# Conv attention, linear attention and a merged feed-forward on one core: moving two SBUF copies from the DMA queue to ScalarE, and reordering a softmax stage

## The chip, the cores and the metric

The kernel runs on one core of a Trainium2 chip. The metric is the device time of one execution in microseconds (us); the time before is the median of three runs, and one profiled execution is read beside it. TensorE is PE in the rows (PEld is its weight load), VectorE is DVE, ScalarE is ACT, GpSimd is POOL, and SyncE is SP; SPq is what SP issues to its DMA queue.

## The reference, cut to what matters

There are four batches of 1024 tokens with 256 channels. Each batch passes a softmax attention with 32 features, a layer norm, a linear ("flow") attention with 8 heads, and a second layer norm; the feed-forward part then merges expert weights by gates that are averages over the tokens.

```python
theta = xf @ W_theta + b_theta
phi = xf @ W_phi + b_phi
g = xf @ W_g + b_g
attn = softmax(theta @ phi.T)
x = x + (attn @ g) @ W_out + b_out
...
q, k, v = split(ln(x) @ W_qkv.T)           # sigmoid on q and k
sink_incoming = 1 / ((q + EPS) . (sum_n k + EPS) + EPS)
source_outgoing = 1 / ((k + EPS) . (sum_n q + EPS) + EPS)
conserved_sink = (q + EPS) . (sum_n k * source_outgoing + EPS) + EPS
conserved_source = clip((k + EPS) . (sum_n q * sink_incoming + EPS) + EPS)
kv = k.T @ (v * softmax(conserved_source) * N)
x = x + ((q @ kv) * sink_incoming * sigmoid(conserved_sink)) @ W_proj.T + b_proj
...
g = mean_n(relu(ln(x) @ gfc1.T + b) @ gfc2.T + b)     # gates
h = relu(ln(x) @ (W1 + g.tv_W1).T + b1m);  out = h @ (W2 + g.tv_W2).T + b2m
```

## The kernel before, in words

Every engine has its own program, written out by hand, and the engines meet at semaphores. A batch has two parts. Part one (called `one`, with batch number n) is the softmax attention; part two (`two`, batch number b) is the first layer norm's product with W_qkv, the flow attention, the second layer norm and the gate product. They overlap: a step runs part two of batch b together with part one of batch b + 1, and it also prepares the transposed input and the projections of batch b + 2 (`ahead`, batch number f). The prologue step has part one of batch 0 and the projections of batch 1; then come steps with (b, n, f) = (0, 1, 2) and (1, 2, 3) in a loop, then (2, 3, none), then (3, none, none). The merge of the expert weights and the feed-forward part follow, and the change does not touch them.

Products of full precision are built from split operands. The scores multiply a stack of three blocks of 32 rows: theta rounded, theta rounded again, and the residue of theta, against phi's residue, phi rounded and phi rounded again. So each of `theta_stack` and `phi_stack` needs one block twice. ACT's `projection` (line 450) writes, for each half of 512 tokens, three pieces out of PSUM with the bias added (line 455): g, theta, phi. The last two raise `stack_hi`. DVE makes the residues (lines 710 to 717), waiting for one `stack_hi` each. SP's `copy_stacks` (line 292) waits for all four and issues two DMAs from SBUF to SBUF, 128 KB each, into the block beside. In SP's program (lines 297 to 309) it stands ahead of loads of t2. PE waits for `stack_hi` ahead of the transposes that open a step (line 1316), and for `stack_lo` and `stack_copied` ahead of the first score matmul (lines 1195 and 1196).

Where the pieces stand in ACT's program: in the prologue step, `projection(f, 0)`, then the square root of the first layer norm of batch n (`layer_std`, line 441), then `projection(f, 1)` (lines 539 to 541). In the loop, `projection(f, 0)` stands between the second norm's root and the rounding of that norm's transposes (`round_transposed`), and `projection(f, 1)` behind the rounding (lines 555 to 558). After them ACT runs four gate pieces (line 565), and between the second and the third of these the root for the first norm of batch n (line 563).

The softmax stage of a step runs the scores transposed, takes exponentials on ACT (line 518, 16 of them, u = 0 to 15), and adds them up in pairs on DVE (`sum_numerators`, seven sums m = 1 to 7, line 761). PE follows with the weighted values in four groups (`weighted_values`, line 1213); group k waits for exponential 4k + 4. PE's score matmul u waits for exponential u - 2. Into this are woven the steps of the flow attention of batch b: PE transposes q and k by chunks of 128 columns (line 1270), ACT and DVE copy each chunk out and sum it on the way (`transposed_qk`: ACT line 462, DVE line 662). The partner sums (line 669) need all chunks. Then come the head dots on PE (line 1279), their copies by DVE (line 685) and ACT (line 469), transposes by token, the reciprocals (line 813), weighted sums on PE (line 1347), a masked product (line 819), sums over columns (line 1353), the partner product (line 679), and the head dots again. Which of these goes after which score matmul is fixed by `softmax_block` (line 1203) with the table at line 1358; where DVE's sums stand among its other instructions is written out in lines 806 to 832.

## Time and profile before

| what | us |
|---|---|
| median of three runs | 641.97 |
| lowest and highest | 638.53, 644.51 |
| the profiled execution | 638.53 |
| its span, first to last instruction | 636.8 |

All rows below come from that one execution, so a sum over them is made against 638.53 and its span of 636.8, not against the median. A row of the timeline gives the start in us from the span's start, the time taken, the engine, the source line, the operation, what it writes and reads with the shapes, how many instructions are merged in the row, and in brackets how long the engine was idle before it and which instruction released it.

### The profile page before, as it was taken

What the parts mean: (1) busy time and instruction counts of PE and PEld (TensorE: products, weight loads), DVE (VectorE), ACT (ScalarE), POOL (GpSimd) and SP (SyncE); (2) the same over time, 40 slices, a digit from 0 to 9 for tenths busy, and PEclk for the clock granted to TensorE, in tenths of its full rate; (3) what the DMA queues carried; (4) which work ended last, traced back from release to release, by engine and by line L of the source; (5) the groups of instructions that cost most, each with busy time, mean ns of one, the idle gap of its engine ahead of it and who ended that gap; (6) DMA issues with size and microseconds to landing.
All of it is one profiled execution on the core that took longest, in us unless ns stands there. A gap on an engine that the chain in (4) does not pass through costs nothing.

```text
span 636.8 us, 10312 instructions
## 1 busy us (share of the span) xinstructions
PE 581.8 (91%) x3708; PEld 475.2 (75%) x3708; DVE 439.6 (69%) x1085; ACT 273.4 (43%) x502; POOL 109.1 (17%) x108
## 2 busy tenths in 40 slices
PE   4897989989899898988987789999999999999994
PEld 2545865858658586576856689998998898898994
DVE  3777666886768867698036656965578778778747
ACT  4166473374733747325544300004444444444541
POOL 4201300014000140002000000004540440441400
PEclk9588999999999999998999889997999999999997
DMA  5603100120000000000600068820000000000001
GB/s 173 222 2 105 44 1 2 67 83 0 0 0 0 16 1 1 1 1 12 256 2 0 2 234 296 290 104 2 1 1 34 15 19 33 3 30 33 0 34 66
DMA packets 11686, 34.79 MB, mean 55 GB/s; under 512 B 2140, under 2 KB 4863, under 8 KB 10632
## 3 DMA queue, kind: packets, MB, share of 16 engines
q1 hardware_dynamic: 10552, 34.16, 15.4%
q8 instruction: 19, 0.31, 0.2%
q10 hardware_dynamic: 1104, 0.23, 0.2%
q14 instruction: 11, 0.09, 0.0%
HBM read 29.14 MB, written 4.19 MB: 52 GB/s over the span
## 4 chain that ended last, share of the span: by engine, by line
PE 72%; DVE 12%; ACT 4%; issue 3%; DVEq 0%; ACTq 0%; POOL 0%
PE ps L1172 27%; PE ps L1480 11%; PE ps L1456 9%; PE ps L1415 4%; PE ps L1162 2%; PE ps L1279 2%; PE ps L1213 2%; PE ps L1200 2%; PE ps L1222 2%; DVE res L1020 1%; DVE qk L856 1%; PE ps L1270 1%; PE ps L1347 1%; DVE q_t L705 1%; PE ps L1465 1%
## 5 line engine op out<-in xcount | busy, mean ns | idle before, releaser
L1079 DVE TENSOR_TENSOR h_lo<-h_f,h_hi 128x512 fp32r<-128x512 f32 x64 | 46.1, 720 | 51.9 <-ACT h_f L590 51.9
L587 ACT ACTIVATE h_hi<-ps,b_now 128x512 fp32r<-128x512 f32 x64 | 44.1, 689 | 84.6 <-PE ps L1172 84.5
L1480 PE MATMUL ps<-w_lo,h_hi 128*128 128x256 f32 x256 | 72.4, 283 | 0.0
L1480 PE MATMUL ps<-w_hi,h_lo 128*128 128x256 f32 x256 | 72.4, 283 | 0.0
L1480 PE MATMUL ps<-w_hi,h_hi 128*128 128x256 f32 x256 | 72.3, 282 | 0.1
L409 POOL TENSOR_TENSOR xb<-xc,b_now 128x256 f32<-128x256 f32 x32 | 36.1, 1158 | 167.7 <-DVE xc L933 98.7
L1456 PE MATMUL ps<-gate_pick,tv_ring 128*128 128x128 f32 x512 | 59.1, 280 | 0.9 <-DVE idle L920 0.9
L1456 PEld LDWEIGHTS ps<-gate_pick,tv_ring 128*128 128x128 f32 x512 | 58.9, 196 | 0.9 <-DVE idle L920 0.9
L1172 PE MATMUL ps<-xc_hi,w_hi 128*128 128x512 f32 x128 | 53.3, 416 | 2.4 <-DVE xc_lo L983 2.3
L723 DVE TENSOR_REDUCE neg_halves<-ps 128x1 f32<-128x512 f32 x64 | 40.0, 685 | 22.2 <-PE ps L1200 22.2
L1480 PEld LDWEIGHTS ps<-w_hi,h_hi 128*128 128x128 f32 x256 | 48.9, 191 | 3.3 <-issue 0.5
L1172 PE MATMUL ps<-xc_lo,w_hi 128*128 128x512 f32 x128 | 51.2, 400 | 0.0
L1172 PE MATMUL ps<-xc_hi,w_lo 128*128 128x512 f32 x128 | 50.8, 397 | 0.0
L1480 PEld LDWEIGHTS ps<-w_lo,h_hi 128*128 128x128 f32 x256 | 48.9, 191 | 2.5
L1480 PEld LDWEIGHTS ps<-w_hi,h_lo 128*128 128x128 f32 x256 | 48.9, 191 | 0.0
L967 DVE TENSOR_TENSOR w_merged<-ps,w_t 128x512 f32 x32 | 35.5, 1127 | 18.5 <-PE ps L1456 18.5
L400 POOL TENSOR_TENSOR idle_pool<-eps_ln 128x1 f32<-128x1 f32 x4 | 1.1, 275 | 272.8 <-ACT val L565 272.8
L1172 PE MATMUL ps<-w_qkv_hi,xn_hi 128*128 128x256 f32 (+1 forms) x128 | 44.8, 350 | 0.3 <-DVE xn_lo L649 0.3
L590 ACT ACTIVATE h_f<-ps,b_now 128x512 f32<-128x512 f32 x64 | 43.6, 682 | 0.0
L1172 PE MATMUL ps<-w_qkv_hi,xn_lo 128*128 128x256 f32 (+1 forms) x128 | 43.4, 339 | 0.0
L1172 PE MATMUL ps<-w_qkv_lo,xn_hi 128*128 128x256 f32 (+1 forms) x128 | 43.3, 338 | 0.0
L575 ACT ACTIVATE xc_hi<-ps 128x512 fp32r<-128x512 f32 x16 | 9.5, 598 | 62.2 <-PE ps L1465 62.2
(217 smaller groups left out, 1259.4 us busy)
## 6 DMA issues: line engine op xcount, KB each, us to landing
tv_ring<-in_L_ffn_tv_W_dram SPq DMA_DIRECT2D x16, 1024.0 KB, 4.9
xin<-in_x_dram SPq DMA_DIRECT2D x4, 1024.0 KB, 4.9
t<-in_x_dram SPq DMA_DIRECT2D x4, 1024.0 KB, 5.1
out_dram<-res SPq DMA_DIRECT2D x7, 512.0 KB, 2.7
w_rows<-in_L_ffn_W_dram SPq DMA_DIRECT2D x2, 1024.0 KB
stage<-in_L_attn_W_qkv_dram SPq DMA_DIRECT2D x1, 768.0 KB
theta_stack<-theta_stack SPq DMA_DIRECT2D x4, 128.0 KB, 2.3
phi_stack<-phi_stack SPq DMA_DIRECT2D x4, 128.0 KB, 2.4
```

The lines of the kernel that those rows point to most:

```text
L409: nc.gpsimd.tensor_tensor(xb[:, half * HT + i, :], xc[:, i, :], b2_now[:, half, :], ALU.add)
L587: nc.scalar.activation(h_hi[:, j, :], ps[:, j % 2, :], ACT.Relu, bias=b1_now[:, half, j:j + 1])
L590: nc.scalar.activation(h_f32[:, j % 2, :], ps[:, j % 2, :], ACT.Relu, bias=b1_now[:, half, j:j + 1]).then_inc(h_act, 1)
L723: nc.vector.tensor_reduce(neg_halves[:, u // 2, u % 2:u % 2 + 1], ps[:, u % 3, :], AX.X, ALU.max, negate=True).then_inc(max_done, 1)
L967: nc.vector.tensor_tensor(dst, src, base.unsqueeze(2).broadcast_to([P, 4, B, 32]), ALU.add).then_inc(bank_free, 1)
L1079: nc.vector.tensor_tensor(h_lo[:, j, :], h_f32[:, j % 2, :], h_hi[:, j, :].bitcast(F32), ALU.subtract).then_inc(h_split, 1)
L1162: last = tr(ps[:, banks[n], i * P:(i + 1) * P], src[:, half * HT + i, c * P:(c + 1) * P], ident[:])
L1172: last = mm(dst, w, m, start=(i == 0), stop=(i == len(terms) - 1))
L1200: mm(ps[:, u % 3, :], theta_stack[0:MAXROW, t * P:(t + 1) * P], phi_stack[0:MAXROW, half * HALF:(half + 1) * HALF], start=True, stop=True) ...
L1415: last = mm(ps[:, 4 + t % 4, 0:C], q_t[:, c, t * P:(t + 1) * P], kv_proj[:, c, :], start=(c == 0), stop=(c == CC - 1))
L1456: last = mm(ps[:, 2 * k + g, i * P:(i + 1) * P], rows, gate_pick[:, s].rearrange("p b r -> p (b r)"), start=(s == 0), stop=(s == 1))
L1480: last = mm(ps[:, 4 + 2 * half + i // 2, (i % 2) * C:(i % 2 + 1) * C], hs[:, j, tok], ws[:, j, :], start=(j == 0 and k == 0 and i % 2 == 0 ...
```

## The change

The two DMAs per batch and their semaphore are taken out. ACT writes the doubled blocks itself: `projection` has five pieces for each half instead of three, and `stack_hi` counts eight per batch. In the loop the first half's pieces are divided: three ahead of the rounding, two behind it, ahead of the second half's five. The waits for `stack_hi` follow the new count. Chunk 1 of the second half of q and k goes from DVE to ACT. DVE's sums of numerators move to earlier places among the handovers. PE's groups of weighted values move from the odd to the even m, one earlier each; the last group stays.

```diff
-        T_ACT = 5
+        T_ACT = 6
...
-            def copy_stacks(n):
-                sp.wait_ge(stack_hi, 4 * n + 4)
-                for stack, rows, copy in ((theta_stack, THETA_ROWS, PHI_ROWS), (phi_stack, PHI_ROWS, G_ROWS)):
-                    sp.dma_start(stack[copy, :].bitcast(F32), stack[rows, :].bitcast(F32)).then_inc(stack_copied, 16)
-
-            copy_stacks(0)
             for b in range(B):
...
-                if b > 1:
-                    copy_stacks(b - 1)
                 sp.dma_start(t2[:, b], x_tok[b]).then_inc(t_loaded, 16)
...
-            copy_stacks(B - 1)
...
-            def projection(n, i):
+            def projection(n, i, pieces=range(5)):
...
-                for rows, dst in ((G_ROWS, g_t), (THETA_ROWS, theta_stack), (PHI_ROWS, phi_stack)):
-                    ins = nc.scalar.activation(dst[rows, half], ps[rows, i, :], ACT.Identity, bias=bias_tpg[rows, 0:1])
+                for k in pieces:
+                    rows, to, dst = ((G_ROWS, G_ROWS, g_t), (THETA_ROWS, THETA_ROWS, theta_stack),
+                                     (THETA_ROWS, PHI_ROWS, theta_stack), (PHI_ROWS, PHI_ROWS, phi_stack),
+                                     (PHI_ROWS, G_ROWS, phi_stack))[k]
+                    ins = nc.scalar.activation(dst[to, half], ps[rows, i, :], ACT.Identity, bias=bias_tpg[rows, 0:1])
...
                 if two:
-                    transposed_qk(b, 1, 0)
+                    for g in range(2):
+                        transposed_qk(b, 1, g)
...
                     if ahead:
-                        projection(f, 0)
+                        projection(f, 0, range(3))
                     round_transposed(xn_hi, xn2_t_ready, xn2_hi, 4, b)
                     if ahead:
+                        projection(f, 0, range(3, 5))
                         projection(f, 1)
...
-                dve.wait_ge(qkt_dve, b * 3 + 3)
+                dve.wait_ge(qkt_dve, b * 2 + 2)
...
-                    dve.wait_ge(stack_hi, n * 4 + i + 1)
+                    dve.wait_ge(stack_hi, n * 8 + 2 * i + 2)
...
-                    for g in range(1, CHUNKS):
+                    for g in range(2, CHUNKS):
                         transposed_qk(b, g)
                     partner_sums(b)
+                    if one:
+                        sum_numerators(n, [1])
                     transposed_dots(b, 0)
                     if one:
-                        sum_numerators(n, [1])
+                        sum_numerators(n, [2])
                     dve.wait_ge(dots_tok, b * 2 + 1)
...
                     if one:
-                        sum_numerators(n, [2])
-
+                        sum_numerators(n, [3])
                     dve.wait_ge(wsum_ready, b + 1)
...
                     if one:
-                        sum_numerators(n, [3])
+                        sum_numerators(n, [4])
                     partner_weighted(b)
                     if one:
-                        sum_numerators(n, [4, 5])
+                        sum_numerators(n, [5])
                     transposed_dots(b, 1)
...
                     pe.wait_ge(stack_lo, n * 4 + 4)
-                    pe.wait_ge(stack_copied, n * 32 + 32)
...
                     if m in between:
                         between[m]()
-                    if m >= 3 and m % 2:
+                    if m >= 2 and m % 2 == 0:
                         weighted_values(m // 2 - 1)
...
                 if one:
-                    pe.wait_ge(stack_hi, n * 4 + 4)
+                    pe.wait_ge(stack_hi, n * 8 + 8)
```

## Rows read from the trace of the kernel before

**Rows 1.** The page: part 1 (busy us, share, instructions), part 4 (the chain).

```profile
PE 581.8 (91%) x3708; PEld 475.2 (75%) x3708; DVE 439.6 (69%) x1085; ACT 273.4 (43%) x502; POOL 109.1 (17%) x108
...
PE 72%; DVE 12%; ACT 4%; issue 3%; DVEq 0%; ACTq 0%; POOL 0%
```

**Rows 2.** One source line, 455: engine, operation, tile, duration min/median/max in ns.

```profile
L455 ACT ACTIVATE phi_stack<-ps,bias_tpg x8: 680/680/683, 13.0 to 215.2; 32x512 fp32r<-32x512 f32 x8
```

**Rows 3.** Timeline of the first batch, PE and DVE.

```profile
15.83 1.02 PE L1189 MATMUL ps<-ident,g_t 32*128 32x32 f32 x8 [2.61 <-ACT phi_stack L455]
...
18.97 1.62 PE L1200 MATMUL ps<-phi_stack,theta_stack 96*128 96x512 f32 x3 [2.12 <-DMA phi_stack<-phi_stack]
19.77 0.69 DVE L723 TENSOR_REDUCE neg_halves<-ps 128x1 f32<-128x512 f32 x1 [2.45 <-PE ps L1200]
```

**Rows 4.** Timeline of the end of the prologue.

```profile
57.98 2.67 DVE L705 TENSOR_SCALAR xn<-t,mean_var,rstd 128x256 f32<-128x256 f32 x8
58.43 0.68 ACT L455 ACTIVATE theta_stack<-ps,bias_tpg 32x512 fp32r<-32x512 f32 x1
59.13 0.68 ACT L455 ACTIVATE phi_stack<-ps,bias_tpg 32x512 fp32r<-32x512 f32 x1
...
60.04 3.47 PE L1162 MATMUL ps<-ident,xn 128*128 128x128 f32 x16 [4.34 <-DVE xn L705]
```

**Rows 5.** Timeline of the look-ahead of the first loop step.

```profile
137.19 0.54 DVE L654 BATCH_NORM_AGGREGATE mean_var<-stats 128x2 f32<-128x6 f32 x7
...
137.81 0.69 ACT L565 ACTIVATE val<-ps,gfc_bias 128x512 f32<-128x512 f32 x1 [0.43 <-PE ps L1172]
...
138.49 0.29 ACT L441 ACTIVATE std<-mean_var,eps_ln 128x8 f32<-128x8 f32 x1
...
140.49 0.76 PE L1162 MATMUL ps<-ident,xn 128*128 128x128 f32 x5
```

**Rows 6.** Timeline of the softmax stage of the first loop step.

```profile
87.67 0.68 ACT L462 ACTIVATE qk_t<-ps,eps_flow 128x512 f32<-128x512 f32 x1
...
88.46 1.28 ACT L518 ACT_TABLE_LOAD   x1
...
90.83 1.92 PE L1279 MATMUL ps<-qk_t,partner 128*32 128x512 f32 x16
...
91.97 0.69 DVE L685 TENSOR_SCALAR dots_t<-ps 128x512 f32<-128x512 f32 x1 [1.64 <-PE ps L1279]
92.58 1.22 DVE L761 TENSOR_TENSOR x_t<-numer 128x1024 f32<-128x1024 f32 x1
...
93.41 2.23 ACT L518 ACTIVATE q_t<-ps 128x512 f32<-128x512 f32 x4
...
94.33 0.96 DVE L813 RECIPROCAL sink_source<-ps 128x128 f32<-128x128 f32 x1 [0.54 <-PE ps L1288]
...
95.34 1.92 PE L1347 MATMUL ps<-qk,sink_source 128*32 128x512 f32 x16 [0.59 <-DVE sink_source L813]
...
97.34 0.69 DVE L819 TENSOR_TENSOR weighted<-ps,head_pick 128x512 f32<-128x512 f32 x1 [0.97 <-PE ps L1347]
...
99.61 0.18 DVE L679 SCALAR_TENSOR_TENSOR partner<-ps,blockdiag 128x16 f32<-128x16 f32 x1 [0.45 <-PE ps L1353]
...
100.08 1.92 PE L1279 MATMUL ps<-qk_t,partner 128*32 128x512 f32 x16
...
105.52 1.06 PE L1213 MATMUL ps<-q_t,g_tok 128*32 128x512 f32 x8
```

**Rows 7.** Timeline of the last batch's transposed chunks, DVE.

```profile
321.69 0.69 DVE L662 TENSOR_SCALAR_CACHE_REDUCE qk_t<-ps 128x512 f32<-128x512 f32 x1
```

**Rows 8.** Windows, softmax stage: stretch, us, busy PE, PEld, DVE, ACT, POOL, then granted clock.

```profile
86.20:107.50 21.30, 19.40 (x143) 9.63 (x142) 14.96 (x21) 13.58 (x26) 0.00 (x0) 1.00 0.01 2
```

**Rows 9.** Windows, PE alone: stretch, its us, busy (count), granted clock, DMA share.

```profile
60.30:63.70 3.40, 3.40 (x19) 0.50 0.72 186
335.90:341.50 5.60, 3.36 (x28) 1.00 0.00 0
```

More of the change, by code:

```diff
@@ L201, in hybrid_kernel @@
             sem, ["masks_made", "consts_made", "wt_ready", "wt_hi", "wt_lo", "w_out_loaded"])
-        (xt_ready, xt_act, xt_dve, proj_ready, stack_hi, stack_copied, stack_lo, gt_ready, g_ready, scores_ready, max_done,
+        (xt_ready, xt_act, xt_dve, proj_ready, stack_hi, stack_lo, gt_ready, g_ready, scores_ready, max_done,
          max_split, max_t_ready, max_rows, st_ready, exp_done, summed, av_ready, ao_ready, x_biased, wout_ready, x1_done) = map(sem, [
-            "xt_ready", "xt_act", "xt_dve", "proj_ready", "stack_hi", "stack_copied", "stack_lo", "gt_ready", "g_ready",
+            "xt_ready", "xt_act", "xt_dve", "proj_ready", "stack_hi", "stack_lo", "gt_ready", "g_ready",
             "scores_ready", "max_done", "max_split", "max_t_ready", "max_rows", "st_ready", "exp_done", "summed",
```

## The prediction

> **What bounds the kernel now.** I read the page first. TensorE (PE) is busy for 581.8 of 636.8 us, and the chain of work that ended last lies on PE for 72% and on VectorE (DVE) for 12% [rows 1]. That mean hides two regimes. From about 368 us on, in the merge and the feed-forward part, PE works almost without a gap and the change touches nothing. Everything touched lies before that, where four batches pass through a ladder of short steps that PE, DVE and ScalarE (ACT) hand to each other. There a step costs what it adds to the handover that ends last. So I read that part with the timeline, engine by engine, at five places: the first batch, the end of the prologue, the look-ahead after the second layer norm, the softmax stage, and the last batch. The waits in brackets tell who is late.
>
> **Part 1, the copies move from the SP queue to ACT.** Eight SBUF-to-SBUF copies go; each batch gets four more ACT pieces (theta and phi, two halves). A piece of that line takes 0.68 us whatever it writes, and successive pieces start 0.70 us apart [rows 2, 4], so a batch pays 4 x 0.70 = 2.8 us of ACT time. What that does differs by place.
>
> *First batch.* PE's g transposes wait for the last piece and start at 15.83; the scores then wait 2.12 us for the copy and start at 18.97 [rows 3]. That wait goes. In its place the transposes start 2.8 later, at 18.63, end 1.02 later, at 19.65, and the scores follow. That is 0.7 us later than now, not 2 us earlier; what is late next is ACT. The residues (the last would end 0.75 after the last piece, at 19.4) are not. VectorE's first maximum is its own bound: it could start at 20.1, after the copy of g, instead of 19.77, so the cost lies between +0.4 and +0.7. I take +0.7, the distance of the PE rows.
>
> *End of the prologue, second batch.* The first half's two extra pieces stand in front of the square root that the first layer norm needs, the second half's two in front of the wait at line 1316 that opens the next step. Now the last piece starts at 59.13 and ends at 59.81, and PE starts its transposes at 60.04, after 4.34 us of idle time [rows 4]; the row names the normalisation as the releaser, but its first four of eight tiles, all that this transpose needs, are done some 1.4 us after 57.98, so the semaphore of the pieces came last. All four pieces count: +2.8. If the normalisation bound it instead, only the two pieces ahead of the root would count, +1.4. I take +2.8.
>
> *Look-ahead, third and fourth batch.* Two of the four pieces fall behind the rounding of the second norm's transposes, as do the other half's two. They delay ACT's gate pieces: the second starts at 137.81 after 0.43 us of waiting, and behind it the root for the next first norm at 138.49 [rows 5]. The added 2.8 eat that wait and push the rest, so the root starts near 140.9, 2.4 later. Its input is complete at 137.7 (137.19 and 0.54), so the root is late for ACT's order alone. DVE's normalisation and PE's transposes (140.49) follow it directly: +2.4 for each of two batches. Hidden completely it would be 0, unhidden 2.8.
>
> The other queues get looser: SP issues the loads of t2 earlier, and what waits for them (POOL's bias) is not on the path. Eight transfers of 128 KB fewer free DMA time that nothing waits for.
>
> One page would make the pieces cheaper. Here they start 0.70 apart and last 0.68: no overlap [rows 2, 4]. The Trainium skill, page "ScalarE: Activation LUTs", section "What ACT_TABLE_LOAD costs", says that ACTIVATEs back to back overlap by about 93 ns; with its formula for a pointer bias, 512 columns would come every 0.61 us. An estimate by that page is 0.35 less per batch, about 1.4 less in all; the row decides.
>
> **Part 2, one transposed chunk goes from DVE to ACT.** In the softmax stage of the second to fourth batch, the head dots (90.83) are queued on PE behind the fourth score matmul, which by the code waits for the first exponential; partner sums that are ready sooner gain nothing there. On ACT the new pass follows the one at 87.67 and pushes the table load for the exponentials from 88.46 to 89.1 [rows 6]: +0.7 (by its 0.68). The first exponential and the head dots slip by as much. In the last batch there are no exponentials; DVE's three passes run back to back, the third from 321.69, and the sums follow [rows 7]. With two, the last can start at the end of PE's transposes: -0.3 (bounds -0.6 and 0).
>
> **Part 3, the order on DVE and PE in the softmax stage.** I follow the ladder with all exponentials 0.7 late [rows 6]. The dots pass (91.97) could run at 92.67. But the first sum now stands in front of it; its four exponentials are done at 92.5 (89.1, the load's 1.28, four at 0.5), it takes 1.22, and the pass starts at 93.7: +1.7. The reciprocal (94.33) now stands behind the second sum, whose two exponentials open the group at 93.41, so 0.7 later and by 95.2; the sum ends at 96.4: +2.0. The weighted sums on PE (95.34) go with it, to 97.4. The third sum fits into DVE's wait for them. Its mask product (97.34) goes to 99.35. There a moved pair of weighted values (1.06 on PE, the row at 105.52) has left the way of the columns, worth up to that; but the fourth sum needs two exponentials whose score matmuls follow the weighted sums (97.4 and 1.8), so they end at 100.6, and it holds DVE until 101.8, so the partner product (99.61) comes at 101.8, +2.2. Before the second head dots PE now also runs a moved pair: 100.08 becomes 102.6, +2.5. After them no pair stands between the dots and the next scores any more, which gives back 0.5. So the last pair, which waits for the last exponential, starts at 107.5 instead of 105.52: +2.0 per stage. From below: PE is busy for 19.40 of the 21.30 us of this stage [rows 8], so filling all its gaps could win 1.9. From above: the late table and four sums uncovered, 0.7 + 4 x 1.2 = 5.5. I take +2.0, which is the ladder by its rows. The first batch's stage is only softmax: the pairs there move inside a stretch in which PE has no gap, 0 (bounds 0 and +1).
>
> **Sum.** 0.7 + 2.8 + 2 x 2.4 + 3 x 2.0 - 0.3 = 14.0 us. Against the profiled execution (638.53 us, span 636.8) that is 652.5. The median of the runs shown is 641.97, 3.4 above it, and the change is the same on it: 656.0. I forecast that.
>
> **Rivals.**
> *The sums fit.* If DVE finishes each moved sum before the handover it stands in front of, a stage pays the late table alone, 0.7 instead of 2.0: 14.0 - 3.9 = 10.1, so 652.1. For it: DVE waits 1.64 and 0.54 us at two of these places [rows 6]. Against it: a sum (1.22) waits for exponentials that come no earlier than the handover.
> *ACT's pieces in the look-ahead are covered:* 14.0 - 4.8 = 9.2, 651.2. Against it: the root waits for nothing but ACT. With both, 5.3, 647.3.
> *PE's queue is the bound (not slower).* PE is busy for 91% of the stage. If the handovers matter less than this, the pairs that move into PE's gaps win up to 1.9 a stage: 8.0 for the rest of the sum minus 5.7 is 2.3, 644.3. It decides from a stage that gets 0.5 us shorter, since then the whole is below 6.4 us. Against it: the gaps exist because PE waits for DVE, and three of four sums lengthen that wait.
> *The clock falls.* After PE's idle 4.34 us the granted clock was at 0.50 for 60.30 to 63.70; after 2.2 us without work up to 338.1 it stayed at 1.00 (5.60 us from 335.90, 3.36 of them busy) [rows 9]. The look-ahead gap grows from almost nothing to about 2.5 us, between these, and the one at 60 us to 7 us. A low stretch of 3.4 us costs at most 1.7; three new ones make 19.1, 661.1. The Trainium skill, page "TensorE: Matmul & The Clock Gate", section "Why this matters for your kernels", speaks for this rival: it warns that idle gaps between bursts of matmuls bring the lower rate back. By that rule the trace agrees at 60 us.
>
> **How the numbers follow.** The forecast has 0.49, with a range of its own of 651 to 660. The sums fit: 0.17. Look-ahead covered: 0.07; both: 0.05. PE's queue: 0.10. The clock: 0.12. The range from 646 to 662 leaves out only PE's queue and stray cases. A measurement of this kernel can tell about 1% (6.4 us) from no change. Slower by more: 0.84, the forecast, the clock, the two single rivals and a little of the rest. Within it: 0.12, from "both" and most of PE's queue. Faster: 0.04, PE's queue with cheaper pieces.
>
> **What would show it.** ACT has ten pieces per batch at 0.70 us. In the first batch the scores start near 19.6 with no wait for a DMA. The transposes near 60 us start near 62.8; in the look-ahead the root starts 2.4 later in its place, and PE idles about 2.5 us before the transposes. The stage from the transposes to the last pair takes about 23.3 instead of 21.3 us, with DVE's sums directly ahead of the dots pass, the reciprocal and the partner product. I am wrong if the stage does not lengthen, or if PE's wait before the first norm's transposes stays below 1 us.

## The result, and the profile after

The changed kernel takes 659.0 us (median of four runs, 656.74 to 662.0) against 640.25 for the kernel before on the same chip (638.22 to 644.51). The ratio is 1.0287, with an interval from 1.0215 to 1.0359: slower by 18.75 us between the medians. The profiled execution took 660.71 us with a span of 659.0; that is 22.2 above the profiled execution of before, which was one of the quickest of its kernel. The tables below compare these two executions, so they add up to 22.2.

Two rows of the page of the changed kernel answer to [rows 1].

```profile
PE 591.7 (90%) x3708; PEld 479.5 (73%) x3708; DVE 437.9 (66%) x1077; ACT 287.1 (44%) x526; POOL 109.4 (17%) x108
...
PE 74%; DVE 11%; ACT 9%; issue 4%; DMA 1%; DVEq 0%; ACTq 0%; POOL 0%
```

ScalarE has 24 instructions and 13.7 us more (287.1 against 273.4), and VectorE has one chunk per batch less. The row that tells most is the chain: ScalarE's share of it rises from 4% to 9%. PE is busy for 9.9 us more although it runs the same 3708 matmuls. Equal work that takes longer points to the clock.

The pieces are as forecast [rows 2]: the row of the changed line has 16 of them where there were 8, at the same median.

```profile
L448 ACT ACTIVATE phi_stack<-ps,bias_tpg x16: 679/681/684, 14.1 to 234.4; 32x512 fp32r<-32x512 f32 x16
```

In the first batch, PE's g transposes and the scores follow each other, and no wait for a DMA stands between them [rows 3]; the timeline of PE and VectorE:

```profile
19.04 1.06 PE L1186 MATMUL ps<-ident,g_t 32*128 32x32 f32 x8 [5.43 <-ACT phi_stack L448]
20.03 4.76 PE L1196 MATMUL ps<-phi_stack,theta_stack 96*128 96x512 f32 x8
...
20.86 3.68 DVE L718 TENSOR_REDUCE neg_halves<-ps 128x1 f32<-128x512 f32 x6 [0.30 <-PE ps L1196]
```

The scores are 1.06 late; 0.41 of it is the start of the execution itself, so 0.65 is the change. At the end of the prologue [rows 4] the order in time is the root, the normalisation, the last two pieces, and then PE's transposes:

```profile
63.43 0.30 ACT L431 ACTIVATE std<-mean_var,eps_ln 128x8 f32<-128x8 f32 x1
...
64.00 2.67 DVE L700 TENSOR_SCALAR xn<-t,mean_var,rstd 128x256 f32<-128x256 f32 x8
...
65.85 1.39 ACT L448 ACTIVATE phi_stack<-ps,bias_tpg 32x512 fp32r<-32x512 f32 x2
...
67.47 3.67 PE L1159 MATMUL ps<-ident,xn 128*128 128x128 f32 x16 [7.16 <-ACT phi_stack L448]
```

Four tiles of the normalisation are done some 1.4 us after 64.00, but the last piece ends at 67.24, and PE starts 0.23 behind it, after 7.16 us of idle time with the piece as the releaser. In the look-ahead [rows 5] the statistics are complete at 148.06, and the root comes at 151.11, directly behind the second gate piece:

```profile
147.52 0.54 DVE L649 BATCH_NORM_AGGREGATE mean_var<-stats 128x2 f32<-128x6 f32 x7
...
150.45 0.68 ACT L560 ACTIVATE val<-ps,gfc_bias 128x512 f32<-128x512 f32 x1
...
151.11 0.30 ACT L431 ACTIVATE std<-mean_var,eps_ln 128x8 f32<-128x8 f32 x1
...
153.12 3.31 PE L1159 MATMUL ps<-ident,xn 128*128 128x128 f32 x16 [2.20 <-DVE xn L700]
...
157.21 0.50 PE L1169 MATMUL ps<-w_qkv_hi,xn_hi 128*128 128x512 f32 x1
```

All of part two stands 10.34 later here than before, so the root is 151.11 - 138.49 - 10.34 = 2.28 late by ScalarE's order. PE's transposes are late by the same, and they have an idle gap of 2.20 us ahead of them that was not there. The softmax stage, in the order of its ladder [rows 6]; all of it starts 7.77 later than before:

```profile
96.91 1.28 ACT L512 ACT_TABLE_LOAD   x1
...
99.28 1.92 PE L1275 MATMUL ps<-qk_t,partner 128*32 128x512 f32 x16
...
100.30 1.22 DVE L756 TENSOR_TENSOR x_t<-numer 128x1024 f32<-128x1024 f32 x1 [2.20 <-ACT numer L512]
...
101.45 0.68 DVE L680 TENSOR_SCALAR dots_t<-ps 128x512 f32<-128x512 f32 x1
103.06 1.22 DVE L756 TENSOR_TENSOR x_t<-q_t,x_t 128x1024 f32<-128x1024 f32 x1 [0.93 <-ACT q_t L512]
104.20 0.95 DVE L810 RECIPROCAL sink_source<-ps 128x128 f32<-128x128 f32 x1
...
105.21 1.92 PE L1343 MATMUL ps<-qk,sink_source 128*32 128x512 f32 x16 [0.27 <-DVE sink_source L810]
...
107.20 0.69 DVE L816 TENSOR_TENSOR weighted<-ps,head_pick 128x512 f32<-128x512 f32 x1
108.89 1.22 DVE L756 TENSOR_TENSOR x_t<-numer,x_t 128x1024 f32<-128x1024 f32 x1 [1.00 <-ACT numer L512]
110.04 0.17 DVE L674 SCALAR_TENSOR_TENSOR partner<-ps,blockdiag 128x16 f32<-128x16 f32 x1
...
110.59 1.92 PE L1275 MATMUL ps<-qk_t,partner 128*32 128x512 f32 x16
...
115.86 1.06 PE L1209 MATMUL ps<-q_t,g_tok 128*32 128x512 f32 x8 [1.02 <-ACT q_t L512]
```

Less 7.77, the steps stand at 91.5 (head dots), 93.7 (dots pass), 96.4 (reciprocal), 97.4 (weighted sums), 99.4 (masked product), 102.3 (partner product) and 102.8 (second head dots); the prediction had 91.5, 93.7, 96.4, 97.4, 99.35, 101.8 and 102.6. The last pair is at 108.1 instead of the 107.5 forecast. Each sum stands directly ahead of the step that it delays, and the first, the second and the fourth wait for ScalarE first (2.20, 0.93 and 1.00 us). The third (at 105.94, not shown) stands ahead of the masked product. The window of the stage, which answers to [rows 8], is 23.87 us instead of 21.30 (columns as there):

```profile
93.97:117.84 23.87, 20.44 (x143) 9.30 (x142) 14.40 (x19) 14.26 (x28) 0.00 (x0) 1.00 0.01 2
```

Windows of PE alone show the clock, as in [rows 9]; the columns are the stretch, its us, PE's busy time and count, the granted clock, the DMA share and GB/s:

```profile
47.60:54.50 6.90, 6.89 (x44) 0.75 0.00 0
55.45:60.31 4.86, 4.86 (x9) 0.74 0.69 248
67.47:71.20 3.73, 3.73 (x17) 0.50 0.00 0
150.92:153.12 2.20, 0.00 (x1) 1.00 0.00 0
153.12:157.20 4.08, 4.08 (x24) 0.58 0.00 0
357.74:360.02 2.28, 0.00 (x0) 1.00 0.00 0
360.02:364.10 4.08, 4.08 (x35) 1.00 0.00 0
```

The two levels of the clock, 1.2 and 2.4 GHz, are 0.50 and 1.00 here. The clock is low for parts of the products with W_out and of the projections of the prologue, where it was at 1.00 before, and behind both look-ahead gaps (the second, 2.29 us before 238.53, is like the first). Behind the gap of 2.28 us in the last batch it is not low, just as it was not there before.

### The profile page after: what moved, and what is told of

Its sections match the earlier page's. It is cut to its first block, busy times and chain, and to the rows that moved or that the text cites. A ratio compares the mean times of both kernels' runs of the same rounds, so it can differ in the third digit from the quotient of the medians.

```text
span 659.0 us, 10308 instructions
## 1 busy us (share of the span) xinstructions
PE 591.7 (90%) x3708; PEld 479.5 (73%) x3708; DVE 437.9 (66%) x1077; ACT 287.1 (44%) x526; POOL 109.4 (17%) x108
## 4 chain that ended last, share of the span: by engine, by line
PE 74%; DVE 11%; ACT 9%; issue 4%; DMA 1%; DVEq 0%; ACTq 0%; POOL 0%
PE ps L1169 25%; PE ps L1476 11%; PE ps L1452 9%; PE ps L1411 4%; PE ps L1159 4%; PE ps L1196 3%; PE ps L1275 2%; PE ps L1209 2%; PE ps L1218 2%; ACT phi_stack L448 2%; PE ps L1232 1%; DVE res L1017 1%; PE ps L1266 1%; DVE qk L853 1%; ACT theta_stack L448 1%
## 5 line engine op out<-in xcount | busy, mean ns | idle before, releaser
L399 POOL TENSOR_TENSOR xb<-xc,b_now 128x256 f32<-128x256 f32 x32 | 36.1, 1156 | 167.9 <-DVE xc L930 98.7
```

Source lines behind the costliest of these rows:

```text
L399: nc.gpsimd.tensor_tensor(xb[:, half * HT + i, :], xc[:, i, :], b2_now[:, half, :], ALU.add)
```

## Where the 22 us come from

Each number is a difference of start times of one PE milestone between the two profiles; what the clock took is read where the same matmuls last longer.

| place | forecast | path | clock |
|---|---|---|---|
| first batch, up to the scores | 0.7 | 0.65 | 0 |
| first batch, softmax stage | 0 | 0.2 | 2.2 |
| end of prologue | 2.8 | 2.8 | 1.5 |
| two look-aheads | 4.8 | 4.6 | 2.3 |
| three softmax stages | 6.0 | 7.6 | 0 |
| last batch | -0.3 | -0.4 | 0 |
| sum | 14.0 | 15.45 | 6.0 |

In the first batch's stage the clock took 0.3 of one pair of weighted values and 1.9 of the products behind it. With 0.4 for the start that is 21.85; the rest of 0.3 arises in the feed-forward part, which is the same in both. So the clock took more than the whole path missed. The theories to tell apart: every term of the path holds and the clock comes on top (mine); the moved sums or the pairs do something else than the ladder says; the pieces are late for another reason than ScalarE's order.

## The experiments: one part at a time

**The copies on ScalarE alone.** The pieces, their counts and their division in the look-ahead; chunk, sums and pairs as before.

```diff
-            copy_stacks(0)
...
-                for rows, dst in ((G_ROWS, g_t), (THETA_ROWS, theta_stack), (PHI_ROWS, phi_stack)):
+                for k in pieces:
...
-                        projection(f, 0)
+                        projection(f, 0, range(3))
                     round_transposed(xn_hi, xn2_t_ready, xn2_hi, 4, b)
                     if ahead:
+                        projection(f, 0, range(3, 5))
                         projection(f, 1)
```

> The kernel before with part 1 alone: ACT writes the doubled blocks, no copies by DMA; chunk 1, DVE's sums and PE's pairs stay as before. Path theory (each part costs what it adds at the handover that ends last): scores of the first batch +0.7 to +1.1, first-norm transposes of the second batch +2.8 more, of the third and fourth +2.3 each more and 1.2 each for a clock that falls in the longer gap, softmax stage unchanged at 21.3 us; together +11. Rival, the clock is most of it: the falls near 47 and 55 us are here too and add about 3, so +14. Rival, ACT's pieces are covered: below +4.

Measured: 649.44 against 641.0, ratio 1.0146 [1.0105, 1.0186]. Scores +1.19 (0.5 of it the start), prologue +2.8 more, look-aheads +2.27 and +2.28, stages 0. That is 8.4 us by the medians, against the 11 expected with a fall of the clock behind each gap. The clock, in the same columns, around the two look-ahead gaps and behind the gap of 2.28 us in the last batch (346.73 to 349.01):

```profile
144.00:151.00 7.00, 4.62 (x33) 1.00 0.00 0
226.00:233.00 7.00, 4.73 (x28) 0.76 0.00 0
349.01:353.00 3.99, 3.99 (x18) 0.50 0.00 0
```

In the look-aheads it fell behind a gap of 2.27 us and not behind one of 2.18; that one fall took 1.2 us. In the last batch it fell behind the gap behind which it stays at 1.00 in the kernel before and in the changed kernel. The path terms stand, and whether a gap of this size brings a fall isn't decided by its length alone.

**The chunk alone.**

```diff
-        T_ACT = 5
+        T_ACT = 6
...
-                    transposed_qk(b, 1, 0)
+                    for g in range(2):
+                        transposed_qk(b, 1, g)
```

> The kernel before with part 2 alone: chunk 1 of the second half goes from DVE to ACT. Path theory: the table load for the exponentials comes 0.7 later in three stages, the last batch gains 0.3; together +1.7, each of the three stages 22.0 instead of 21.3 us. Rival, DVE's load is the bound: stages shorter, -1 to -2.

Measured: 642.85, ratio 1.0032 [1.0007, 1.0056]; each stage +0.66, the late table load. As expected.

**The sums alone.** VectorE's first five sums in their new places, the rest as before.

```diff
                     partner_sums(b)
+                    if one:
+                        sum_numerators(n, [1])
                     transposed_dots(b, 0)
                     if one:
-                        sum_numerators(n, [1])
+                        sum_numerators(n, [2])
...
```

> The kernel before with DVE's sums of numerators at the earlier places alone. Path theory: without the late table the dots pass comes 1.1 later, the reciprocal 1.4, the partner product about 2.6, the last pair of weighted values about 2.2; together +6.6. Rival, the sums fit into DVE's waits: within 1 of no change. Rival, the late table is what makes them collide: +2 or less.

Measured: 645.87, ratio 1.0118 [1.0055, 1.018]; the stages +2.62, +2.60 and +2.33. The direction is right, the size is 0.1 to 0.4 a stage more than the 2.2 expected.

**The pairs alone.**

```diff
-                    if m >= 3 and m % 2:
+                    if m >= 2 and m % 2 == 0:
```

> The kernel before with PE's groups of weighted values on the even m alone. Path theory: the first pair goes into the gap before the weighted sums, the second delays the second head dots by 0.4 and frees the scores behind them; a stage changes by -0.5 to +0.2, three stages -1.5 to +0.6. In the first batch no change, unless the clock falls behind the denser stretch: then the output products near 46 us and the projections near 54 us run at the lower clock, +1 to +3. Rival, PE's queue is the bound: -2 per stage, -5 together.

Measured: 644.35, ratio 1.0073 [1.005, 1.0096]; every stage +1.0, the first batch's too (there a stretch at the low clock is part of it, in which one pair took 1.94 instead of 1.06; the run with the chunk alone, with the old pairs, has that stretch too and is 0.5 longer). A miss: I had thought the pairs neutral or a gain.

## The experiments: the softmax stage within the change

The parts alone give 0.66 + 2.6 + 1.0 = 4.3 per stage, the change has 2.57. So at least two parts share something.

**The pairs back.** The changed kernel with the pairs on odd m again.

```diff
-                    if m >= 2 and m % 2 == 0:
+                    if m >= 3 and m % 2:
```

> The changed kernel with PE's pairs of weighted values back on the odd m; all else of the change stays. e4 showed the early pairs alone at +1.0 per stage. Theory that the parts add up: each stage loses 1.0 less, 1.6 over the kernel before instead of 2.6, and the first batch's stage too; about -4 against the changed kernel. Rival, the sums' lateness hides the pairs or lives from them: a stage stays at 2.6 or comes to 3.3 (0.7 and 2.6), so the early pairs give back 0 to 0.7; 0 to +2 against the changed kernel. If the low clock at 48 to 58 us came from the denser first stage, it goes here, -3; if it is a matter of where the stretches of the clock happen to fall, it may come or not.

Measured: 665.66 against 640.76, ratio 1.0397 [1.0354, 1.044]. The first stage is 3.27 longer than before, which is 0.66 + 2.6; it is the only one of the three without a low stretch of the clock. So within the change the early pairs give back 0.7, where alone they cost 1.0. The theory that the parts add up is out. In the first batch the 0.5 of the pairs and the two low stretches near 47.7 and 54.6 are gone; the total is worse all the same, because the clock was low in other places (the second stage +4.93, the third about +6.3).

**The sums back.** The changed kernel with the sums in their old places.

```diff
                     partner_sums(b)
-                    if one:
-                        sum_numerators(n, [1])
                     transposed_dots(b, 0)
                     if one:
-                        sum_numerators(n, [2])
+                        sum_numerators(n, [1])
...
```

> The changed kernel with VectorE's sums back in their old places: copies on ScalarE, the chunk on ScalarE and the early pairs stay. If the parts of the softmax stage add up as they did alone (chunk +0.67, early pairs +1.0), each of the three stages is 1.7 us longer than before, instead of 2.57 with the sums moved too; the sums then cost 0.9 within the change against 2.6 alone. Rival: the sums are what the stage pays (2.6 in the kernel before), and without them the early pairs fill gaps, so the stage is at most 0.7 longer than before, the late table alone, and the total falls by 5.6 us. The first batch's stage keeps its +0.5 by either, and the look-aheads their +2.3.

Measured: 660.34 against 639.82, ratio 1.0315 [1.0279, 1.0352]. The stages are +1.68, +1.67 and +1.67, which is 0.66 + 1.0; the rival's 0.7 is out. Why the pair costs here shows in the timeline:

```profile
108.12 1.06 PE L1207 MATMUL ps<-q_t,g_tok 128*32 128x512 f32 x8
...
108.23 0.18 DVE L674 SCALAR_TENSOR_TENSOR partner<-ps,blockdiag 128x16 f32<-128x16 f32 x1
...
109.12 0.73 PE L1216 MATMUL ps<-theta_stack,phi_stack 112*128 112x512 f32 x2
109.78 1.92 PE L1273 MATMUL ps<-qk_t,partner 128*32 128x512 f32 x16
```

The partner product is done at 108.41, but PE is in the early pair until the score matmuls at 109.12, and the second head dots start at 109.78, 1.37 behind the product; before it was 100.08 - 99.79 = 0.29 [rows 6]. In the changed kernel the same pair runs while VectorE is still in the fourth sum, and the dots start 0.38 behind the product. So pair and sum stand side by side there, and the pair costs little. That the early pairs even give back 0.7 shows in the run with the pairs back: a pair stands there between the weighted sums and the score matmuls that feed the fourth sum, and this sum and the partner product come 0.85 us later in their stage than in the changed kernel. With the sums back, the stages are 0.8 to 0.9 shorter than in the changed kernel, but the median did not fall (660.34 against 659.0): the low stretch behind the first look-ahead was 6.8 us long instead of 3.4, and the low stretches of the prologue were those of the changed kernel.

**The second sum behind the reciprocal.** The changed kernel with one sum put back.

```diff
                     if one:
-                        sum_numerators(n, [2])
...
-                        sum_numerators(n, [3])
+                        sum_numerators(n, [2, 3])
                     dve.wait_ge(wsum_ready, b + 1)
```

> The changed kernel with the second of VectorE's sums put behind the reciprocal, as before the change; all else stays. By my ladder the reciprocal was 2.0 us late because this sum stood in front of it: it waits for two exponentials and then takes 1.22. So the reciprocal and the weighted sums on PE come 1.1 us earlier in their stage, the masked product some 0.7 earlier (the third sum then ends later), and the stage is 0.7 to 1.1 shorter: 1.5 to 1.9 longer than before instead of 2.57. Rival: the last pair follows the chain of exponentials, whose score matmuls stand on PE behind the same steps; then the reciprocal comes earlier and the stage is 2.57 all the same. Total: 2 to 3 us less than the changed kernel by the first, the same by the second; the clock's falls may shift by as much.

Measured: 661.5 against 639.82, ratio 1.0332 [1.0284, 1.038]; the stages +2.43, +2.43 and +2.34. VectorE in the first loop step's stage, from the timeline:

```profile
103.14 0.96 DVE L808 RECIPROCAL sink_source<-ps 128x128 f32<-128x128 f32 x1 [1.19 <-PE ps L1282]
104.02 1.16 DVE L756 TENSOR_TENSOR x_t<-q_t,x_t 128x1024 f32<-128x1024 f32 x1
105.77 1.23 DVE L756 TENSOR_TENSOR x_t<-q_t,x_t 128x1024 f32<-128x1024 f32 x1 [0.59 <-ACT q_t L512]
106.91 0.69 DVE L814 TENSOR_TENSOR weighted<-ps,head_pick 128x512 f32<-128x512 f32 x1
```

This execution's stage starts 0.16 earlier than the changed kernel's, so the reciprocal (104.20 there) is 0.9 earlier by its own, but the masked product (107.20 there) only 0.13: the third sum now holds it, since it still waits for its exponentials (0.59 here, 0.79 in the changed kernel). My expected 0.7 to 1.1 is a miss: the stage is shorter by 0.13 or 0.14, because the next sum takes over the delay. The rival was nearly right (2.43 where it had 2.57): what paces the third sum is the exponentials, whose score matmuls stand on PE behind the early pair.

## The experiments: where the pieces wait

**Pieces in ScalarE's idle time.** Part one, with PE's first projection drawn ahead of the last attention products, and a half's pieces ahead of the second norm's root, where ScalarE had 6.96 us of idle time.

```diff
+                        if ahead and t in (2, 3):
+                            ...
                     if ahead:
-                        for i in range(2):
-                            projection(f, i)
+                        projection(f, 1)
...
                         next_transposed(f, 0, range(4))
+                        nc.scalar.activation(warm[:], eps_ln[:], ACT.Sqrt)
+                        projection(f, 0)
                     layer_std(std, mean_var, mv2_ready, std2_ready, b + 1)
...
```

> Part 1 alone as in e1, with ACT's pieces of the third and fourth batch moved into ACT's idle time: PE makes the first half's projection between the attention products, ACT writes that half's five pieces before the second norm's root (with a root on a spare column ahead, so that the table is there), three of the second half's behind the root and two behind the rounding. The same ten pieces are written. Theory, the place of the pieces is the price and not ACT's time: the two look-aheads cost 0 (at most 0.3) instead of 2.3 and the 1.2 of the clock; the second batch still +2.8 and the first +0.7 to +1.1; together +4, against +8.4 in e1. Rival, ACT's time itself is the price: as e1. Rival, PE's attention products are slowed by the projection between them: +1 per look-ahead.

Measured: 646.32 against 640.76, ratio 1.0121 [1.0074, 1.0168]. The look-ahead costs 1.73 in the first loop step and 1.8 in the second, instead of 2.28, and behind the first norm's gaps the clock did not fall. One low stretch came at 218.3, behind the second norm's gap of the second step; it took less than 0.1. ScalarE and PE from the second norm's root to the first norm's transposes, in the timeline:

```profile
135.31 0.30 ACT L432 ACTIVATE std<-mean_var,eps_ln 128x8 f32<-128x8 f32 x1 [1.91 <-DVE mean_var L650]
...
137.32 1.09 PE L1158 MATMUL ps<-ident,q_t 128*128 128x128 f32 x8 [2.27 <-DVE q_t L701]
...
144.41 0.29 ACT L432 ACTIVATE std<-mean_var,eps_ln 128x8 f32<-128x8 f32 x1
...
146.41 1.09 PE L1158 MATMUL ps<-ident,xn 128*128 128x128 f32 x8
```

The first norm's root at 144.41 is 5.92 later than before, and so are the second norm's transposes at 137.32: between the two nothing is lost any more. So it was ScalarE's order that made the root late. The expected 0 to 0.3 is a miss, and the rival of a delay by the projection (1 us) was nearer. The 1.73 comes from my own edit, ahead of all this: half of PE's projection now stands in front of attention products that the second norm needs, and PE waits 2.27 us for the normalisation behind them, which it did for 0.55 before. The projection had been hiding that wait.

**PE's wait for the pieces put later.** Part one alone, with the wait for `stack_hi` ahead of the third of the four groups of the first norm's transposes.

```diff
-                if one:
-                    pe.wait_ge(stack_hi, n * 8 + 8)
                 if two:
-                    transposes(xn1, xn1_ready, TILES, xn1_t_ready, range(4, 8), b, free=gh_done)
+                    transposes(xn1, xn1_ready, TILES, xn1_t_ready, range(4, 8), b, free=gh_done,
+                               late=(stack_hi, n * 8 + 8) if one else None)
```

> The copies on ScalarE alone, and PE's wait for the eight pieces moved from the opening of the step to the third of the four groups of transposes of the first norm. With the wait at the opening, the distance from the first batch's scores to these transposes grew by 2.8 us (four pieces), and I said that the semaphore of the pieces was last there. If that is so, the transposes now follow the normalisation, which only the two pieces ahead of the root delay: its first four tiles were done some 0.7 before PE started, so the distance grows by 1.4 - 0.7 = 0.7 instead of 2.8, and the first product with W_qkv comes at about 4.45 - 2 = 2.5 us later than before instead of 4.45. Rival: the root's lateness is the bound all along; then the distance still grows by 1.4 or more. Second rival: the rounding of these transposes stands behind the pieces in ScalarE's own program, so the transposes come earlier but the products do not, and the first product with W_qkv stays at about +4.4. The look-aheads keep their +2.3 each. Total, against 8.4 of that part with the wait at the opening: 6.5 by the first, 7.5 by the second, 8.4 by the last.

Measured: 647.23 against 640.61, ratio 1.0105 [1.0061, 1.0148]. The timeline of the end of the prologue, as in [rows 4]:

```profile
60.50 0.30 ACT L431 ACTIVATE std<-mean_var,eps_ln 128x8 f32<-128x8 f32 x1
...
61.07 2.67 DVE L699 TENSOR_SCALAR xn<-t,mean_var,rstd 128x256 f32<-128x256 f32 x8
...
62.51 3.89 PE L1158 MATMUL ps<-ident,xn 128*128 128x128 f32 x16 [5.12 <-DVE xn L699]
...
62.92 1.38 ACT L448 ACTIVATE phi_stack<-ps,bias_tpg 32x512 fp32r<-32x512 f32 x2
```

The transposes now start while ScalarE is still in its pieces (62.92 to 64.3), and VectorE's normalisation is the releaser. From the projections to these transposes the distance grew by 0.78 instead of 2.80, and to the first product with W_qkv by 1.31 instead of 3.18. That the semaphore of the pieces was last there is shown; the rivals, a root that binds all along and a rounding that holds the products, are out.

## The experiments: the clock

**The changed kernel without its look-ahead gap.** Two spare products on PE ahead of the transposes that open a step.

```diff
+                if one and two:
+                    pe.wait_ge(x1_done, b * TILES + TILES)
+                    for k in range(2):
+                        mm(ps[:, 2, :], ident[:], x_t[:, 0, 0:HALF], start=True, stop=True)
                 if one:
                     pe.wait_ge(stack_hi, n * 8 + 8)
```

> The changed kernel with two spare products (128 columns, 512 wide, 1.7 us in all at the full clock) on PE ahead of the transposes that open a step, in the gap in which PE waits; their result is not used. Theory, the gap brings the lower clock: in the two look-aheads the 1.2 us between transposes and first product goes, -2.3, and the low stretch at 65 us gets shorter; nothing else moves. Rival, the clock falls whatever PE does there, or the lost 1.2 is not of the clock: no change.

Measured: 660.32 against 640.76, ratio 1.0304 [1.0271, 1.0337]. Windows of PE, with the columns as above, in the prologue's products and behind the first look-ahead:

```profile
71.00:75.00 4.00, 4.00 (x14) 0.50 0.00 0
154.30:157.33 3.03, 2.69 (x24) 1.00 0.00 0
```

In the window from 154.30, behind the filled gap, the clock is now at 1.00, and the 1.17 us between the transposes and the first product is gone in both look-aheads (0.06 and 0.00). But the clock was low in two places where it had not been, or longer: for 10.2 us from 65.4 (the products behind the prologue, +2.06), and in the second stage (+1.5). In the prologue the two spare products run at the start of the gap and leave 5.44 us of it; the clock is at 0.50 behind it as before, and the stretch that I expected shorter got longer. In the six kernels that leave the look-ahead gaps of 2.2 to 2.3 us open, the clock fell behind nine of twelve; behind the two filled ones it did not. This speaks for the gap as the cause of those two falls, and the total did not gain.

**The kernel before without its three long gaps.** Four spare products each, at the end of the prologue and ahead of the last two batches' second norm.

```diff
+                    pe.wait_ge(x1_done, TILES)
+                    for k in range(4):
+                        mm(ps[:, 2, :], ident[:], x_t[:, 0, 0:HALF], start=True, stop=True)
...
+                    if not ahead:
+                        pe.wait_ge(x1_done, B * TILES)
...
+                        for k in range(4):
+                            mm(ps[:, 2, :], ident[:], t2[:, 0, 0:2, :].rearrange("p t c -> p (t c)"), start=True, stop=True)
```

> The kernel before with four spare products (3.4 us at the full clock) in each of its three long gaps on PE: at the end of the prologue and ahead of the second norm's transposes of the third and fourth batch; their result is not used. Theory: the low stretches at 60, 289 and 357 us go, and each gives back 1.3 (16 transposes in 2.2 instead of 3.5), -3.9 together. Rival, a spare product delays the transposes behind it: +0.4 or less per gap. Rival, the low clock there does not depend on the gap: no change.

Measured: 637.72 against 640.76, ratio 0.9955 [0.9936, 0.9975]: a little faster than both kernels. The transposes and the g transposes behind the prologue's gap take 2.67 instead of 4.11 us. The falls behind all three gaps are gone; one came at 339.0 and one at 52.3 instead. The one at 339.0 stands in the last batch's gap of 2.28 us, which was not filled and behind which the clock had stayed up in the kernel before.

**The same, with the first batch's gaps filled and PE's wait put later** (that wait's edit is the one shown above, with the old counts).

```diff
                     for i in range(2):
                         projection(0, i)
+                    for k in range(2):
+                        mm(ps[:, 2, :], ident[:], x_t[:, 0, 0:HALF], start=True, stop=True)
...
+                if isinstance(n, int) and n == 0 and u == 0:
+                    for k in range(2):
+                        mm(ps[:, 2, :], ident[:], x_t[:, 0, 0:HALF], start=True, stop=True)
```

> The kernel before with the spare products of the earlier run in its three long gaps (their result is unused), two more spare products behind the first batch's projections, two more ahead of its first score product, and the wait for the pieces moved to the third group of the first norm's transposes. The first batch runs at the low clock from 15.9 to 36.4 us after PE has idled 2.61 and 2.12 us. If those gaps bring it, the low stretch is gone or shorter, and the score products no longer take 0.60 each; but the maxima of VectorE take 0.69 each and pace them, so the gain is in the transposes and the matmuls behind the scores, about 1 to 2 us by the first product with w_out. The moved wait gives at most 0.7 more. Expected: 2 to 3 us below the kernel before with spare products alone, so a ratio of 0.991 to 0.993. Rival: the low stretch starts anyway, since PE is idle ahead of the first transposes for 5.9 us; then the spare products run at half speed, 1.8 us each pair instead of 0.9, hide in the gaps of 2.6 and 2.5, and the ratio stays at 0.995.

Measured: 638.54 against 640.61, ratio 0.996 [0.9932, 0.9989]. It is faster than the kernel before, and not to be told from the run without the extra products. Windows of PE in the first batch:

```profile
16.00:24.00 8.00, 6.17 (x21) 1.00 0.56 180
24.50:31.00 6.50, 6.50 (x19) 0.50 0.72 302
```

The first window was at 0.50 from 15.9 on in the kernel before; now the clock stays up until 24.5 and is low for 6.8 and 3.4 us instead of 20.5. The scores and what stands behind them gain only 0.36 us by it (from the first g transposes to the first transposed scores), because VectorE's maxima pace them. By the first product with W_qkv, counted from the same place, the kernel is 0.5 us ahead of the run above, and later low stretches (369.3, 434.1) take that back. The expected 2 to 3 us is a miss.

## Why the prediction was right, and where it was off

*The verdict* was slower, and the time fell into the likeliest case's own range (651 to 660). The increase was 18.75 us where I had 14; the softmax stages, the first batch's stage and the clock make the difference. That the time lies inside the range is partly luck: the clock, which is in no term of the sum, took more than all that the path missed, and the profiled execution (660.71) is above the range. The median is nearer to the 661.1 of the clock's rival than to the 656.0 forecast.

*First batch, +0.7:* 0.65. ScalarE took the place of the copy as the late one, as forecast.

*End of the prologue, +2.8:* 2.8, and the run with the wait put later shows that the semaphore of the pieces was last, not the normalisation.

*Look-aheads, 2 x 2.4:* 2.29 and 2.28. The root was late for ScalarE's order alone; with pieces in idle time the root was not late at all. The pieces behind the rounding were priced by the row at 0.70 apart, and so they came: from 146.26 to 148.36 there are three in 2.10 us. The estimate by the Trainium skill, page "ScalarE: Activation LUTs", section "What ACT_TABLE_LOAD costs", of 0.61 apart doesn't agree with that row for these pieces of 32 partitions with a bias from a tile.

*Softmax stage, 3 x 2.0:* 2.57, 2.57 and 2.47. This is a term that was mis-sized. The ladder held within 0.1 us down to the masked product. Its last steps were off: the fourth sum let the partner product go at 102.3 instead of 101.8, and of the 0.5 that I gave back behind the second head dots, little came. By the runs, the sums cost 2.6 where I had 1.8 (2.0 less the late table's 0.7, plus the 0.5 given back), and the early pairs give back 0.7. That the sums fit, with 0.7 a stage, is out.

*Last batch, -0.3:* -0.4, of which 0.2 lies in the stretch where the chunk is [rows 7].

*First batch's softmax stage, 0:* +0.5. The step that failed is "the pairs there move inside a stretch in which PE has no gap": one place earlier, the first pair starts while the clock is still low (until 37.5), and takes 1.36 us instead of 1.06:

```profile
36.85 1.36 PE L1209 MATMUL ps<-numer,g_tok 128*32 128x512 f32 x8
```

This is 0.3 of the 0.5. The rest goes with a wait for exponentials (0.23 us of idle time ahead of a score matmul). Three runs with the old pairs and the copies on ScalarE don't have the 0.5; the fourth, with PE's wait put later, has 0.9, and there a low stretch from 36.1 holds the first pair (1.94).

*The clock, 0.12:* this rival came true beside the forecast, not in its stead, and that is the largest miss. I had treated the two as exclusive. The step that failed is the reading of one gap: 2.29 us in the last batch, with the clock at 1.00 behind it [rows 9]. From that I left the falls out of the forecast. The clock is at 1.00 behind the same gap in the changed kernel, and at 0.58 in the windows behind the gaps of 2.20 and 2.29 in the look-aheads. Even that one gap was no safe witness: in eight of the fourteen profiled kernels the clock falls within that gap or at most 1.8 us behind it. The price came out by luck (5.1 us for three falls; 6.0 for all that came): the two look-ahead falls cost 1.17 each instead of 1.7, the longer low stretch behind the prologue's gap 0.3, and the other 3.4 stand ahead of the prologue's gap, where the rival has none. The Trainium skill, page "TensorE: Matmul & The Clock Gate", section "Why this matters for your kernels", warns of idle gaps between bursts of matmuls, and the gaps that it means are longer than those in the look-aheads here. By that rule the trace agrees behind the prologue's gap (0.50 behind 7.16 us) and the last batch's (1.00 behind 2.28 us); in the look-aheads (0.58 behind 2.20 us) it doesn't, and the measurement decides. Filling the look-ahead gaps took those falls away.

*The look-ahead covered, or both:* out, by the 2.28 above. *PE's queue is the bound, 0.10:* out as well. Against the forecast of gaps that the pairs fill stands the run with the pairs alone, +1.0 per stage.

What stays open: why the clock fell near 48 in the first batch, and in three of these runs again near 54.6. It fell near 48 in the four runs that have both the copies on ScalarE and the early pairs (the changed kernel, the one with spare products, the sums back, the second sum back), and in none of the others, of which three have a fall near 52; PE has no idle gap over 1.4 us in the 20 us ahead of it. The runs show that it goes with that combination, not what sets it off. Equally open is why equal gaps were followed by a fall in one kernel and not in another. Neither its length nor its place alone decides it: the last batch's gap is 2.28 us long and starts at 335.95 in the run with the first batch's gaps filled, 2.29 us and 335.85 in the kernel before, and the clock is low behind the first (0.55 from 338.23 to 342.00) and not behind the second [rows 9]. Each trace is one execution; where the clock falls in the others of the same kernel is not on record.

## What to carry to other kernels

A move from a DMA queue to an engine is free only where that engine is not in the chain: list each place where the engine's new instructions stand, and look there for the wait behind them, since the same four pieces cost 0.65, 2.8 and 2.3 us at three places. Where two edits delay the same handover, price them together: early pairs cost 1.0 us a stage with the old order of the sums and gave back 0.7 with the new one. When an edit opens a gap on PE, add a possible fall of the clock to the forecast's own range rather than hold it as a rival; one gap of that size behind which the clock stayed up does not show that the size is harmless.

## What the runs showed of the hardware

The granted clock fell behind PE gaps of 2.20 and 2.29 us in the look-aheads of the changed kernel, and behind one of two gaps of about 2.2 in the run with the copies alone. Behind the last batch's gap of 2.28 us it stayed up in the changed kernel and fell in the run with the copies alone. Each fall in the look-aheads of the changed kernel took 1.17 us of the same matmuls. Spare products took the falls away behind the two look-ahead gaps of the changed kernel and behind the three long gaps of the kernel before; in the prologue of the changed kernel, where they left 5.44 us of the gap, they did not. In all three runs with them the clock was then low at a place where it had been up, so the totals moved by -3.0, -2.1 and +1.3 us (the last against the 659.0 of the changed kernel, from another series) instead of by the sum of the falls removed.
